# First stage of a six-stage transformer kernel: order of transfers, key normalisation from PSUM, and when scores may start

**Profile.** One profiled execution on the slowest core, in us unless ns is written; L12 is line 12 of the kernel. 1 busy time (PEld: TensorE's weight loads), 2 busy tenths in 40 slices (PEclk: granted clock), 3 DMA queues, 4 the chain that ended last, 5 costly groups with the idle time before them and its releaser, 6 DMA issues.

```text
span 695.0 us, 21604 instructions
## 1 busy us (share of the span) xinstructions
PE 569.2 (82%) x8469; PEld 440.0 (63%) x8469; DVE 480.8 (69%) x1894; ACT 298.3 (43%) x851; POOL 163.3 (23%) x209
## 2 busy tenths in 40 slices
PE   3958768577996689999998999996688988898857
PEld 2625544255884588888888888885366656665535
DVE  1567828965444677777777777773589898989882
ACT  2857825135555433323323233332454555554501
POOL 3234543108000000000000000000653466336600
PEclk9969989798998555555555555555899999999995
DMA  8800000001002000000000000000000000000000
GB/s 339 367 1 1 1 4 1 2 11 33 1 1 91 3 3 0 0 0 0 0 0 0 0 0 0 0 0 1 0 1 1 0 2 1 0 1 1 0 1 8
DMA packets 6056, 15.26 MB, mean 22 GB/s; under 512 B 2640, under 2 KB 3288, under 8 KB 5504
## 3 DMA queue, kind: packets, MB, share of 16 engines
q1 hardware_dynamic: 5296, 11.19, 4.4%
q10 hardware_dynamic: 720, 3.55, 1.3%
HBM read 14.60 MB, written 0.13 MB: 21 GB/s over the span
## 4 chain that ended last, share of the span: by engine, by line
PE 37%; DVE 33%; ACT 14%; issue 11%; POOL 2%; DMA 1%; DVEq 1%; SPq 0%; ACTq 0%; POOLq 0%
PE bank L1688 7%; PE bank L1597 6%; PE bank L1756 5%; ACT esp L678 3%; PE bank L1548 2%; DVE ssum L1144 2%; ACT a L664 2%; ACT e L680 2%; PE bank L1535 2%; DVE rz L1181 2%; DVE zs L1179 2%; DVE asp L1134 2%; DVE opre L1120 2%; DVE w L1201 2%; DVE esp L1163 1%
## 5 line engine op out<-in xcount | busy, mean ns | idle before, releaser
L474 POOL MEMSET ctxT<- 128x128 f32 x1 | 0.3, 316 | 303.9 <-DVE xres L1188 303.9
L1597 PE MATMUL bank<-esp,qblk 128*128 128x1 f16 (+1 forms) x2048 | 66.6, 166 | 0.7 <-ACT esp L678 0.7
L1597 PE MATMUL bank<-hsp,kT 128*128 128x2 f16 x2048 | 63.6, 166 | 2.2 <-DVE hsp L1172 1.7
L664 ACT ACTIVATE a<-opre 128x4 f32<-128x4 f32 x64 | 13.1, 205 | 115.3 <-DVE opre L1132 115.3
L1597 PEld LDWEIGHTS bank<-esp,qblk 128*128 128x128 f16 x2048 | 61.3, 104 | 1.2 <-ACT esp L678 1.1
L1597 PEld LDWEIGHTS bank<-hsp,kT 128*128 128x128 f16 x2048 | 60.0, 104 | 3.1 <-DVE hsp L1169 1.7
L1214 DVE SCALAR_TENSOR_TENSOR T<-bank,bct,T 128x256 f32<-128x256 f32 x112 | 46.4, 473 | 2.2 <-PE bank L1769 2.2
L1597 PE MATMUL bank<-asp,lsp 128*128 128x4 f16 x768 | 30.7, 168 | 16.3 <-DVE asp L1134 16.3
L1597 PEld LDWEIGHTS bank<-asp,lsp 128*128 128x128 f16 x768 | 25.4, 105 | 27.8 <-DVE asp L1134 27.7
L1201 DVE TENSOR_TENSOR_SCAN qblk<-ctxT,bank 128x512 f32<-128x512 f32 x32 | 37.7, 1207 | 5.7 <-PE bank L1756 5.3
L1201 DVE TENSOR_TENSOR_SCAN w<-kT,bank 128x512 f32<-128x512 f32 x32 | 37.5, 1205 | 1.1 <-PE bank L1756 1.1
(11 more groups left out here) (327 smaller groups left out, 1399.2 us busy)
## 6 DMA issues: line engine op xcount, KB each, us to landing
w<-in_w_dram SPq DMA_DIRECT2D x2, 2048.0 KB
ctxT<-in_ctxT_dram SPq DMA_DIRECT2D x8, 256.0 KB, 13.5
wqkv<-in_qkvT_dram ACTq DMA_DIRECT2D x1, 1536.0 KB, 12.0
w<-in_mw_dram SPq DMA_DIRECT2D x1, 1024.0 KB, 5.2
lw<-in_lw_dram SPq DMA_DIRECT2D x1, 960.0 KB, 19.7
rows<-in_rows_dram ACTq DMA_DIRECT2D x1, 772.0 KB, 8.2
wqkv<-in_fw_dram SPq DMA_DIRECT2D x1, 532.0 KB, 3.5
T<-in_mask_dram ACTq DMA_DIRECT2D x1, 512.0 KB, 6.2
```

The source lines that it names most:

```text
L664: act.activation(a32[:, g, :], opre[:, g, :], ACT.Tanh).then_inc(sem["at_32"], 1)
L1597: return pe.matmul(out, lhsT, rhs, start=start, stop=stop, skip_group_check=True)
```

**Timings so far.**

| what | before |
|---|---|
| time, median of 3 (lowest to highest) | 694.99 us (694.54 to 697.08) |
| the profiled execution: its time, its span | 696.79 us, 695.0 us |
| TensorE busy over the span | 569.2 us (82%) |
| VectorE, ScalarE, GpSimd busy | 480.8, 298.3, 163.3 us |
| TensorE busy from 15 to 35 us | all of it |
| TensorE busy from 0 to 10 us, from 35 to 40 us | 0.19 us, 2.60 us |
| mean DMA rate from 10 to 30 us | 407 to 446 GB/s |
| end of the transfers of the first stage's stretch | about 33 us |

**Reference program.**

```python
x = x + _L0_xattn_ref(_layernorm(x), ctx_1024, mask, Wq, bq, Wkv, bkv, qn_w, qn_b, kn_w, kn_b, Wo, bo)
...
q = (x @ Wq.T + bq).reshape(b, s1, h, d)
kv = (y @ Wkv.T + bkv).reshape(b, s2, 2, h, d)
k, v = (kv[:, :, 0], kv[:, :, 1])
q = _ln(q, qn_w, qn_b) * scale          # mean and variance over the 8 values of a head
k = _ln(k, kn_w, kn_b)
attn = jnp.einsum('bihd,bjhd->bhij', q, k)
attn = jnp.where(padding_mask[:, None, None, :], attn, -jnp.inf)
p = jax.nn.softmax(attn, axis=-1)
ctx = jnp.einsum('bhij,bjhd->bihd', p, v).reshape(b, s1, c)
out = ctx @ Wo.T + bo
```

**Patch.** The constants are reordered, so that what the first stage needs (identity, two averaging matrices, head masks) stands in the first 388 columns, and these are transferred alone; the rest of `cst` comes later. x and vec are issued by ScalarE's queue, everything else by SyncE's in one order. The centred copy on ScalarE is gone: VectorE reads the projection from PSUM, adds the bias and multiplies by the root; the weight has moved into GpSimd's operation. Projections rotate over four banks (6, 0, 1, 7). Scores use banks 0, 1, 4, 5 and transposes banks 2, 3. The scores of sequence b wait for its own keys, no longer for all keys.

```diff
-C_ID, C_CB8, C_BLK8, C_CB64, C_BLK64, C_ROT, C_COS, C_SIN, C_CAUSAL, C_HM, C_HM16, C_IOTA, C_NEG = np.cumsum(
-    [0, P, P, P, P, P, P, S, S, S, 4, 16, 8]).tolist()
+C_ID, C_CB8, C_BLK8, C_HM, C_CB64, C_BLK64, C_ROT, C_COS, C_SIN, C_CAUSAL, C_HM16, C_IOTA, C_NEG = np.cumsum(
+    [0, P, P, P, 4, P, P, P, S, S, S, 16, 8]).tolist()
...
-        CENTRED = (0, 1, 14)
+        KB = (6, 0, 1, 7)
+        XS = (0, 1, 4, 5)
...
         def _(sp):
-            sp.dma_start(x_in[:, :, :], arr["x"].rearrange("(j p) d -> p j d", p=P)).then_inc(sem["d_x"], 16)
-            sp.dma_start(cst[:, :], arr["cst"]).then_inc(sem["d_par"], 16)
+            sp.dma_start(cst[:, 0:C_CB64], arr["cst"][:, 0:C_CB64]).then_inc(sem["d_par"], 16)
             sp.dma_start(wx[:, :], arr["wx"]).then_inc(sem["d_par"], 16)
             for b in range(B):
                 sp.dma_start(ctxT[:, b * SK:(b + 1) * SK], arr["ctxT"][:, b * SK:(b + 1) * SK]) \
                   .then_inc(d_ctx[b], 16)
+                if b == 3:
+                    sp.dma_start(mask8[:, :], bass.AP(tensor=arr["mask"].tensor, offset=0, ap=[[0, P], [1, B * SK]])) \
+                      .then_inc(sem["d_mask"], 16)
+                    sp.dma_start(cst[:, C_CB64:], arr["cst"][:, C_CB64:]).then_inc(sem["d_rows"], 16)
+            sp.dma_start(rows[:, :], arr["rows"]).then_inc(sem["d_rows"], 16)
+            sp.dma_start(wqkv[:, :], arr["qkvT"]).then_inc(sem["d_attn"], 16)
+            sp.dma_start(projT[:, :], arr["projT"]).then_inc(sem["d_attn"], 16)
...
-                    ins = pool.tensor_scalar(kT[:, (s - 1) * SK:s * SK], T[:, 8 + s % 2, :], 1.0, v("kb"),
+                    ins = pool.tensor_scalar(kT[:, (s - 1) * SK:s * SK], T[:, 8 + s % 2, :], v("kw"), v("kb"),
                                              ALU.mult, ALU.add)
...
-            pool.wait_ge(sem["d_rows"], 16)
+            pool.wait_ge(sem["d_rows"], 32)
...
         def _(act):
+            act.dma_start(x_in[:, :, :], arr["x"].rearrange("(j p) d -> p j d", p=P)).then_inc(sem["d_x"], 16)
             act.dma_start(vec[:, :], arr["vec"]).then_inc(sem["d_par"], 16)
-            act.dma_start(mask8[:, :], bass.AP(tensor=arr["mask"].tensor, offset=0, ap=[[0, P], [1, B * SK]])) \
-               .then_inc(sem["d_mask"], 16)
-            act.dma_start(rows[:, :], arr["rows"]).then_inc(sem["d_rows"], 16)
-            act.dma_start(wqkv[:, :], arr["qkvT"]).then_inc(sem["d_attn"], 16)
-            act.dma_start(projT[:, :], arr["projT"]).then_inc(sem["d_attn"], 16)
...
             def k_square(s):
-                if s >= 3:
-                    act.wait_ge(sem["k_hat"], s - 2)
-                act.activation(T[:, CENTRED[s % 3], 0:w], bank[p][:, 0:w], ACT.Identity, bias=bias)
-                act.activation(T[:, 2 + p, 0:w], bank[p][:, 0:w], ACT.Square, bias=bias).then_inc(sem["k_sq"], 1)
+                act.activation(T[:, 2 + p, 0:w], bank[KB[s % 4]][:, 0:w], ACT.Square, bias=bias).then_inc(sem["k_sq"], 1)
...
             def k_hat(s):
-                dve.scalar_tensor_tensor(out=T[:, 8 + p, 0:w], in0=T[:, CENTRED[s % 3], 0:w], scalar=v("qw" if s == 0 else "kw"),
-                                         in1=T[:, 6 + p, 0:w], op0=ALU.mult, op1=ALU.mult) \
+                dve.scalar_tensor_tensor(out=T[:, 8 + p, 0:w], in0=bank[KB[s % 4]][:, 0:w], scalar=bias,
+                                         in1=T[:, 6 + p, 0:w], op0=ALU.add, op1=ALU.mult) \
                    .then_inc(sem["k_hat"], 1)
...
             def k_proj(s):
-                if s >= 2:
-                    pe.wait_ge(sem["k_sq"], s - 1)
+                if s >= 4:
+                    pe.wait_ge(sem["k_hat"], s - 3)
...
             def x_scores(b):
                 if b == 0:
                     pe.wait_ge(sem["qblk_ready"], 4)
-                    pe.wait_ge(sem["k_done"], 1 + B)
                     pe.wait_ge(sem["v_evac"], B)
-                    pe.wait_ge(sem["k_rstd"], 1 + B)
+                    pe.wait_ge(sem["k_hat"], B - 1)
                 else:
                     pe.wait_ge(sem["x_max"], XG * b)
+                pe.wait_ge(sem["k_done"], b + 2)
```

More of the change, by code:

```diff
@@ L405, in _ @@
                 if s == 0:
-                    ins = pool.tensor_scalar(T[:, 10, 0:TOK], T[:, 8, 0:TOK], 1.0, v("qb"), ALU.mult, ALU.add)
+                    ins = pool.tensor_scalar(T[:, 10, 0:TOK], T[:, 8, 0:TOK], v("qw"), v("qb"), ALU.mult, ALU.add)
                 else:
-                    ins = pool.tensor_scalar(kT[:, (s - 1) * SK:s * SK], T[:, 8 + s % 2, :], 1.0, v("kb"),
+                    ins = pool.tensor_scalar(kT[:, (s - 1) * SK:s * SK], T[:, 8 + s % 2, :], v("kw"), v("kb"),
                                              ALU.mult, ALU.add)
                 ins.then_inc(sem["k_done"], 1)
-            pool.wait_ge(sem["d_rows"], 16)
+            pool.wait_ge(sem["d_rows"], 32)
             pool.wait_ge(sem["d_x"], 16)
@@ L554, in x_copy_pt @@
                     act.wait_ge(sem["x_pv"], i // XG - 1)
-                act.activation(x_probT(i), bank[4 + i % 2][:, :], ACT.Copy).then_inc(sem["x_pt"], 1)
+                act.activation(x_probT(i), bank[2 + i % 2][:, :], ACT.Copy).then_inc(sem["x_pt"], 1)
             for i in range((B + 1) * XG):
@@ L822, in k_hat @@
                     dve.wait_ge(sem["k_done"], s - 1)
-                dve.scalar_tensor_tensor(out=T[:, 8 + p, 0:w], in0=T[:, CENTRED[s % 3], 0:w], scalar=v("qw" if s == 0 else "kw"),
-                                         in1=T[:, 6 + p, 0:w], op0=ALU.mult, op1=ALU.mult) \
+                bias = xw[:, 2 * D:2 * D + 1] if s == 0 else xw[:, 2 * D + 1:2 * D + 2]
+                dve.scalar_tensor_tensor(out=T[:, 8 + p, 0:w], in0=bank[KB[s % 4]][:, 0:w], scalar=bias,
+                                         in1=T[:, 6 + p, 0:w], op0=ALU.add, op1=ALU.mult) \
                    .then_inc(sem["k_hat"], 1)
@@ L853, in x_max @@
                     dve.wait_ge(sem["x_tr"], i - XR + 1)
-                dve.tensor_tensor_reduce(x_soft(i), bank[g][:, :], maskb[:, b * SK:(b + 1) * SK],
+                dve.tensor_tensor_reduce(x_soft(i), bank[XS[g]][:, :], maskb[:, b * SK:(b + 1) * SK],
                                          1.0, -FLOOR, ALU.add, ALU.min, xneg[:, i:i + 1]).then_inc(sem["x_max"], 1)
@@ L865, in x_copy_pt @@
                     dve.wait_ge(sem["x_pv"], i // XG - 1)
-                dve.tensor_copy(x_probT(i), bank[4 + i % 2][:, :]).then_inc(sem["x_ptd"], 1)
+                dve.tensor_copy(x_probT(i), bank[2 + i % 2][:, :]).then_inc(sem["x_ptd"], 1)
             def x_heads(b):
@@ L1351, in k_proj @@
             def k_proj(s):
-                if s >= 2:
-                    pe.wait_ge(sem["k_sq"], s - 1)
+                if s >= 4:
+                    pe.wait_ge(sem["k_hat"], s - 3)
                 if s == 0:
                     pe.wait_ge(sem["ln_xT"], 1)
-                    pe.matmul(bank[0][:, 0:TOK], xw[:, D:2 * D], xnT[:, :], start=True, stop=True) \
+                    pe.matmul(bank[KB[0]][:, 0:TOK], xw[:, D:2 * D], xnT[:, :], start=True, stop=True) \
                       .then_inc(sem["k_proj"], 1)
@@ L1360, in k_proj @@
                 pe.wait_ge(d_ctx[b], 16)
-                pe.matmul(bank[s % 2][:, :], xw[:, 0:D], ctxT[:, b * SK:(b + 1) * SK], start=True, stop=True) \
+                pe.matmul(bank[KB[s % 4]][:, :], xw[:, 0:D], ctxT[:, b * SK:(b + 1) * SK], start=True, stop=True) \
                   .then_inc(sem["k_proj"], 1)
@@ L1388, in x_scores @@
                     pe.wait_ge(sem["qblk_ready"], 4)
-                    pe.wait_ge(sem["k_done"], 1 + B)
                     pe.wait_ge(sem["v_evac"], B)
-                    pe.wait_ge(sem["k_rstd"], 1 + B)
+                    pe.wait_ge(sem["k_hat"], B - 1)
                 else:
                     pe.wait_ge(sem["x_max"], XG * b)
+                pe.wait_ge(sem["k_done"], b + 2)
                 for g in range(XG):
                     own = slice(32 * g, 32 * g + 32)
-                    pe.matmul(bank[g][:, :], qblk[own, 0, b, :, :], kT[own, b * SK:(b + 1) * SK],
+                    pe.matmul(bank[XS[g]][:, :], qblk[own, 0, b, :, :], kT[own, b * SK:(b + 1) * SK],
                               start=True, stop=True).then_inc(sem["x_score"], 1)
@@ L1402, in x_transpose @@
                     x_turned(pe, i - 2)
+                elif i == 0:
+                    pe.wait_ge(sem["k_rstd"], 1 + B)
                 for c in range(KC):
-                    ins = pe.transpose(bank[4 + i % 2][:, c * P:(c + 1) * P], x_soft(i)[:, c * P:(c + 1) * P], ident)
+                    ins = pe.transpose(bank[2 + i % 2][:, c * P:(c + 1) * P], x_soft(i)[:, c * P:(c + 1) * P], ident)
                 ins.then_inc(sem["x_tr"], 1)
@@ L1411, in x_pv @@
                     pe.wait_ge(sem["x_oT"], b - 1)
+                elif b == 0:
+                    pe.wait_ge(sem["k_hat"], 1 + B)
                 for c in range(KC):
```

**Estimate beforehand.** The prediction took the kernel to be bound in turn by a transfer, TensorE and a hand-over. 4.0 + 2.55 = 6.5 us, with perhaps 0.3 more, gave 695.0 - 6.8 = 688.2 us, range 685.8 to 690.4.

**Effect.** The kernel now needs 1.0% less time.

| | before | after |
|---|---|---|
| time, median (lowest to highest, runs) | 695.25 us (694.54 to 697.08, 4) | 688.5 us (687.22 to 689.72, 4) |
| ratio, 95% interval | | 0.9897 [0.988, 0.9913] |
| span of the profiled execution | 695.0 us | 687.2 us |
| ScalarE busy over the span | 298.3 us | 293.1 us |

The kernel became 6.75 us faster by the medians, 7.8 us by the two traces. Nearly all of it is made in the first stage: the residual at the end of the first stage is written at 86.92 us instead of 94.24 (7.3 us sooner), at the end of the second at 147.4 instead of 154.7, of the third at 208.1 instead of 215.8, and the last at 684.5 instead of 692.3. What the first stage gains, no later stage takes back; the half microsecond that they add is no more than what separates two executions.

What follows compares the result with a forecast made beforehand.

Steps and rivals of the forecast that it cites:

- The predicted time: Whole kernel: 688.2 us instead of 695.0, range 685.8 to 690.4; chance of faster by over 0.5% 0.91.
- The start: Before the first matmul: last needed byte lands at 5.8 us instead of 9.77, gaining 4.0 us, all on the path.
- The first sequence no longer waits for its transfer: First sequence of the key steps: its wait for its transfer goes, perhaps 0.3 us.
- Eight sequences: Key steps: TensorE has no gap, 0.86 + 0.89 + 0.86 us each; no matmul goes away, so no gain.
- The later mask does no harm: Start: the later mask holds only GpSimd, whose 3.61 us pass is over before keys need it.
- Hand-over: From keys to scores: first scores follow the last variance matmul and VectorE goes on at once, gaining 2.55 us.
- What follows moves forward unchanged: After the first masked maximum: the same chain, moved forward, with no further gain.
- The way to a slower kernel: Eight sequences: TensorE stays at its lower clock, its 21 us double, about 709 us; chance of slower 0.03.

**Why the prediction was right, and where a step of it was not.**

The main cause, outright: the engines start sooner, for which it is enough that x no longer stands in front of the constants on their queue (4.2 us at the end of the key steps, 3.9 of them with x moved alone), and 2.7 to 2.8 us come from letting the first scores start before the last key is written. The evidence is in four numbers. With the transfers of the change alone the kernel took 690.61 us instead of 695.58. With the transfers of before, except that x goes first on ScalarE's queue, and with the changed computation, it took 689.89 us, and its last variance matmuls started at 31.57 us, against 31.28 with the whole change and 35.47 before. With x kept in front, the constants split and the second queue full it took 693.5. And the full change with its scores waiting for all keys again took 691.55 us instead of 688.5.

- *The predicted time.* 688.2 us in a range of 685.8 to 690.4; measured 688.5. Right. By the traces the parts are 4.18 us for the start and the first sequence (4.3 predicted), 2.72 for the hand-over (2.55), 0.4 in the rest of the stage and 0.5 in the later stages (nothing); the traces differ by 1.1 us more than the medians.
- *The start: 4.0 us, because only 455 KB (the transfers add up to 450) instead of 846 stand on the queue up to `wx`, beside a nearly empty second queue.* The size was close: the first matmul starts 3.55 us sooner, and the first variance matmul 4.18 us sooner. The reason was wrong, and this is the step that failed. Neither the fewer bytes nor the empty second queue is needed once x has moved: with all 462 KB of constants first, `wx` landed 3.8 us after its issue instead of 3.4; with mask and later weights back on the second queue, after 3.3. Moving x out from in front of the constants is enough; whether emptying the second queue would have been enough with x in front was not tried. Nor is `wx` the last to land now: it is there at 4.6 us, and vec, behind x on the other queue, at 6.2. That is why the first matmul gained 3.55 us and not 5. So the close size is luck in part: `wx` came 1.2 us before the 5.8 us that the prediction gave for the last needed byte, and vec, to which it gave no time of its own, 0.4 us after.
- *The first sequence no longer waits for its transfer: 0.3 us.* From the first matmul to the first variance matmul it was 7.81 us before and 7.18 after, 0.63 us less. 0.19 lie before the query's projection. 0.10 lie between the query's and the first key projection, where that transfer was what the weight load waited for, and 0.15 in the first key projection, whose first matmul took 1.22 us instead of 1.06 (the weight load had started only 0.01 us before it and takes 0.33; that this is the same wait is inferred). Together 0.25, so the term was about right. The other 0.19 lie in the value matmuls, of which more run at twice the speed. The rows, first of the kernel before, then of the one after:

```profile
14.11 0.50 PEld L1361 LDWEIGHTS bank<-ctxT,xw 128*128 128x128 f32 x2 [0.60 <-DMA ctxT<-in_ctxT_dram]
14.12 1.22 PE L1361 MATMUL bank<-ctxT,xw 128*128 128x512 f32 x1
```

```profile
9.86 0.76 PEld L1362 LDWEIGHTS bank<-ctxT,xw 128*128 128x128 f32 x2
10.28 1.06 PE L1362 MATMUL bank<-ctxT,xw 128*128 128x512 f32 x1
```

- *Eight sequences: nothing.* Right. TensorE needs 0.86 + 0.89 + 0.86 us for each before and after, and from the first to the last variance matmul it takes 17.85 and 17.84 us. ScalarE went from 4.72 to 3.57 us busy of the 5 us from 25 to 30, and TensorE had no gap in either.
- *The later mask does no harm.* Right: GpSimd's pass over the mask moved from 7.49 to 10.80 us and ended at 14.4, before GpSimd was needed for the query at 15.7.
- *Hand-over: 2.55 us, VectorE's idle time between the last key and the first maximum.* Right in mechanism; 2.72 us between the traces of before and after, 2.84 us when the changed kernel's scores wait for all keys again. The rest comes from the last key itself, which took VectorE 0.75 us instead of 0.84, and from the maximum following it without any gap: from start to start it is 0.67 us instead of 3.39.
- *What follows moves forward unchanged.* Nearly: the gain grows from 6.91 us at the first maximum to 7.32 at the end of the stage. In the chain of waits the scores of the third sequence took 1.83 us instead of 2.02 and the product with the values behind them 1.01 instead of 1.20, since TensorE came back to its full clock while those scores ran, and in the kernel before only after them.
- *The way to a slower kernel: the lower clock lasts through the eight sequences, 709 us.* It did not happen. The matmuls at the start run at half speed as before, and are over that by the second key's projection, which takes 1.02 us in both traces. The prediction set 2.08 us of a timeline against 0.86 us of the chain of waits; in the timeline the later ones take 1.02, so the factor is two, and that is the doubling it reckoned with.

Why x in front is so dear, the traffic of the two queues tells in the main. These are the profile's packets (here mostly one row of a transfer each) and megabytes, for the kernel before and for the one with only x moved:

| stretch, us | SyncE's queue (constants, context) | ScalarE's queue |
|---|---|---|
| before, 0 to 4 | 329 packets, 0.34 MB (0.13 of them x) | 166, 0.22 MB |
| before, 4 to 7 | 146, 0.38 MB | 156, 0.64 MB |
| before, 7 to 9.8 | 140, 0.25 MB | 138, 0.92 MB |
| only x moved, 0 to 4 | 164, 0.52 MB | 192, 0.09 MB |
| only x moved, 0 to 5.3 | 321, 0.80 MB | 414, 0.28 MB |

The total up to 4 us is nearly the same (0.57 and 0.61 MB), but with x in front only 0.21 MB of it are constants, instead of 0.52. Afterwards both queues were served nearly the same number of packets, so what counts is how long the rows on each are: from 7 to 9.8 us the constants' queue, by then mostly `wx` with 2 KB to a row, went beside the transfer `rows` with 6 KB to a row, and got 0.25 of 1.17 MB. With x and vec (512 bytes and 1 KB to a row) on the other queue instead, all of `cst` and `wx` had landed by 5.3 us, before the mask (4 KB to a row) had moved much. The mask pays for it: it landed 6.2 us after its issue in the kernel before and 5.2 with the split alone, but 6.4 and 7.8 us with both x and vec ahead of it. The Trainium skill, "DMA: Bandwidth & Descriptors", section "Queues, rings and completion order", says that each engine takes turns between the queues that have work, a packet at a time. The equal counts of these stretches agree with that. How the cost divides between x's rows on the constants' queue and the mask behind vec alone on the other is not shown: for that, x would have to be moved to the end of a queue.

**What to carry to other kernels.**

When engines wait for a handful of constants, list what each queue carries ahead of the last one that lands, and who lands last after the change: here moving one 128 KB transfer with short rows to the other queue was worth 3.9 of the 4.2 us that all new transfers together gave. Look at the row lengths on both queues, too: in these traces two busy queues were served about the same number of rows (140 and 138 from 7 to 9.8 us of the kernel before), and the one with 2 KB rows got 0.25 MB where the other got 0.92. A wait for "all of it" at the seam of two phases is priced by the idle time of the engine that starts the next phase, from the end of its own last work; if that work is in order on the same engine, no earlier start of others can give more. Taking work off an engine that nobody waits for gave nothing by itself here.

**What the runs showed of the hardware.**

An earlier start is not passed on in full. From the first matmul to the start of the last variance matmuls, the same work took 24.65 us in the kernel before given only the new transfers (first matmul at 6.17) and 24.89 in the changed kernel with all constants in one transfer (5.61), but 25.70 in the changed kernel with mask and later weights back on the second queue (5.01) and 25.73 with no transfer but x moved (5.84); in the changed kernel itself it took 25.02. So the kernel that began at 5.01, 1.16 us sooner than the one that began at 6.17, reached the end of the key steps only 0.11 us sooner. What differs between these two is how many of the first matmuls run at half the speed. Their timelines, the one that began at 5.01 first, same lines of work (values of the first sequence, the query's variance, the second key projection):

```profile
10.78 1.91 PE L1368 MATMUL bank<-wx,ctxT 128*128 128x128 f32 x8
12.49 0.97 PE L1377 MATMUL bank<-T,cst 128*128 128x256 f32 x2
13.30 1.02 PE L1362 MATMUL bank<-ctxT,xw 128*128 128x512 f32 x2
```

```profile
11.90 1.23 PE L1369 MATMUL bank<-wx,ctxT 128*128 128x128 f32 x8
12.97 0.60 PE L1378 MATMUL bank<-T,cst 128*128 128x256 f32 x2
13.41 1.02 PE L1363 MATMUL bank<-ctxT,xw 128*128 128x512 f32 x2
```

The eight value matmuls take 1.91 us in one and 1.23 in the other, and 1.05 later on. The profile's granted clock is 1.00 from the first microsecond in all of them, so here the durations tell the level (1.2 GHz at first, then 2.4) and the granted clock does not. The Trainium skill, "TensorE: Matmul & The Clock Gate", section "What's actually happening", says that the slow state is the default, that activity lifts it, and that the moment varies between runs of one kernel. The traces agree: TensorE had been idle before its first matmul in all of them, started slow, and became fast at no fixed distance from it.

After the key steps the clock falls, and there the granted clock does show it. These are stretches of 2 us of the kernel after (from and to, length, then busy us and count of TensorE, its weight loads, VectorE, ScalarE and GpSimd, then granted clock, DMA share, GB/s):

```profile
34.00:36.00 2.00, 0.23 (x4) 0.00 (x0) 1.51 (x3) 0.89 (x2) 0.96 (x2) 1.00 0.04 17
36.00:38.00 2.00, 0.00 (x0) 0.00 (x0) 1.73 (x9) 1.52 (x5) 1.81 (x3) 0.76 0.02 4
38.00:40.00 2.00, 1.28 (x8) 0.51 (x8) 1.82 (x5) 1.51 (x4) 1.54 (x3) 0.50 0.00 0
...
46.00:48.00 2.00, 2.00 (x27) 0.69 (x27) 0.87 (x2) 0.42 (x2) 0.22 (x1) 0.68 0.00 0
48.00:50.00 2.00, 1.66 (x33) 1.25 (x23) 1.79 (x8) 1.59 (x4) 1.24 (x2) 1.00 0.00 0
```

TensorE was idle from 34.2 to 38.7 us, and fell to its lower level (0.50, 1.2 GHz) meanwhile; the scores of the second sequence then took 2.09 us where those of the first, at 33.09, had taken 1.14. In the kernel before the granted clock was 0.50 or on its way there or back from 40 to 56 us, in the kernel after from 36 to 48. In this pair of traces the change moved the stretch forward and shortened it from 16 to 12 us; it did not remove it.
